# Delta recurrence: the output masks, the scaling and the clip move from VectorE to ScalarE and GpSimd

**Profile.** One profiled execution on the slowest core, in us unless ns is written; L12 is line 12 of the kernel. 1 busy time (PEld: TensorE's weight loads), 2 busy tenths in 40 slices (PEclk: granted clock), 3 DMA queues, 4 the chain that ended last, 5 costly groups with the idle time before them and its releaser, 6 DMA issues. The chain is left out here.

```text
span 9663.2 us, 109509 instructions
## 1 busy us (share of the span) xinstructions
PE 7027.6 (73%) x30368; PEld 3886.1 (40%) x30368; DVE 6509.9 (67%) x20186; ACT 2564.0 (27%) x3981; POOL 436.0 (5%) x321
## 2 busy tenths in 40 slices
PE   6999999977788996555526566565565678898596
PEld 1333333234454664333213343333343355565364
DVE  6777777752235666554799999999999468644201
ACT  3555555542112331111111111111110123222121
POOL 0000000000000000000000000000000034200202
PEclk8999999988768997776656566556555789998698
DMA  2222222211300000000000000000000000001123
GB/s 60 28 28 28 28 28 28 28 45 60 123 0 28 0 0 15 0 0 6 0 1 0 2 2 0 2 2 0 1 2 1 22 30 29 9 0 57 59 72 96
DMA packets 154184, 221.16 MB, mean 23 GB/s; under 512 B 41797, under 2 KB 108412, under 8 KB 151686
## 3 DMA queue, kind: packets, MB, share of 16 engines
q1 hardware_dynamic: 147718, 200.16, 8.9%
q0 software_dynamic: 6144, 16.79, 0.6%
HBM read 131.28 MB, written 34.47 MB: 17 GB/s over the span
## 5 line engine op out<-in xcount | busy, mean ns | idle before, releaser
L365 DVE TENSOR_REDUCE la_mx_half<-la_pM 128x1 f32<-128x512 f32 x2048 | 1329.5, 687 | 350.5 <-PE la_pM L568 345.9
L461 ACT ACTIVATE la_pt<-la_pS 128x1024 f32<-128x1024 f32 x1024 | 1024.2, 1025 | 799.8 <-PE la_pS L602 799.5
L568 PE MATMUL la_pM<-la_kS,la_qS 96*128 96x512 bf16 x2048 | 719.3, 390 | 39.9 <-DVE la_mx_half L365 19.9
L602 PE MATMUL la_pS<-la_qS,la_kS 99*128 99x512 bf16 x2048 | 612.1, 380 | 0.7
L616 PE MATMUL la_pO<-la_pt,la_v 128*17 128x512 f32 x4096 | 539.1, 598 | 0.0
L2155 PE MATMUL ds_ps<-ds_qm,ds_past 128*128 128x128 f32 x448 | 129.6, 442 | 518.8 <-issue 502.4
L1858 DVE SCALAR_TENSOR_TENSOR ds_states<-ds_states,ds_shrink,ds_update 128x256 f32<-128x256 f32 x1024 | 490.8, 479 | 0.0
L568 PEld LDWEIGHTS la_pM<-la_kS,la_qS 96*128 96x128 bf16 x2048 | 162.1, 97 | 750.4 <-DVE la_mx_half L365 672.5
L1852 DVE SCALAR_TENSOR_TENSOR ds_update<-ds_ks,ds_vs 128x256 f32 (+1 forms) x1024 | 427.2, 417 | 0.0
L1864 DVE TENSOR_REDUCE ds_peak<-ds_states 128x1 f32<-128x256 f32 x1024 | 422.9, 413 | 0.1
L2072 PE MATMUL ds_ps<-ds_wqkv,ds_xnT 128*128 128x512 f32 (+1 forms) x512 | 322.2, 772 | 30.2 <-ACT ds_xnT L1944 30.2
(11 more groups left out here) (535 smaller groups left out, 14060.2 us busy)
## 6 DMA issues: line engine op xcount, KB each, us to landing
se_eW<-in_eW SPq DMA_DIRECT2D x32, 1024.0 KB, 9.6
se_eWg<-in_eWg SPq DMA_DIRECT2D x16, 1024.0 KB, 11.6
re_w<-in_re_w SPq DMA_DIRECT2D x16, 1024.0 KB, 9.6
la_qS<-la_qp SPq DMA_DIRECT2D x128, 96.0 KB, 2.7
la_kS<-la_kp SPq DMA_DIRECT2D x128, 96.0 KB, 3.1
mw_w<-in_mw_w SPq DMA_DIRECT2D x4, 2304.0 KB, 13.6
x_sb<-in_x SPq DMA_DIRECT2D x8, 1024.0 KB, 12.0
la_qS<-la_qp SPq DMA_DIRECT2D x128, 64.0 KB, 3.1
```

The lines of the kernel that those rows point to most:

```text
L365: dve.tensor_reduce(mx_half[:, w // NPART, w % NPART // 8, w % 8 // 2, w % 2:w % 2 + 1], pM[:, bank, :], AX.X, ALU.max).then_inc(turn_take ...
L461: act.activation(pt[:, u % 4, :, :], pS[:, 2 * pr:2 * pr + 2, :], ACT.Exp).then_inc(p_ready, 1)
L568: pe.matmul(pM[:, bank, :], qS[0:QK_ROWS, place, t * P:(t + 1) * P], kS[0:QK_ROWS, place, half * HALF:(half + 1) * HALF], start=True, stop ...
L602: ins = pe.matmul(pS[:, 2 * pr + jj, :], kS[0:QK_ROWS + 3, place, kt * P:(kt + 1) * P], qS[0:QK_ROWS + 3, place, half * HALF:(half + 1) * ...
```

**Timings so far.**

| what | value |
|---|---|
| median of three runs | 9678.48 us |
| profiled execution, its own time | 9665.0 us |
| its span | 9663.2 us |
| VectorE busy over the span | 6509.9 us (67%) |
| TensorE busy over the span | 7027.6 us (73%) |
| GpSimd busy over the span | 436.0 us (5%) |
| stretch 6400 to 6800 us, inside the recurrence: VectorE busy | 389.29 us |
| the same stretch: TensorE, ScalarE, GpSimd busy | 234.71, 56.24, 0.00 us |
| a mask, VectorE, 128x512 out of PSUM, 256 of them | 684 ns median |
| the scaling, VectorE, 128x256 out of PSUM, 64 of them | 418 ns median |
| the clip, VectorE, 128x256 in SBUF, 64 of them | 287 ns median |

**Computes.**

```python
def step(state, qkv):
    q_t, k_t, v_t = qkv
    v_old = jnp.einsum('bhd,bhde->bhe', k_t, state)
    delta = jnp.clip(v_t - v_old, -CLAMP, CLAMP)
    update = jnp.clip(BETA * k_t[..., :, None] * delta[..., None, :], -CLAMP, CLAMP)
    state = state + update
    m = jnp.max(jnp.abs(state), axis=(-2, -1), keepdims=True)
    state = jnp.where(m > STATE_CAP, state * 0.9, state)
    o = jnp.clip(jnp.einsum('bhij,bhj->bhi', state, q_t), -CLAMP, CLAMP)
    return (state, o)
final_state, outs = jax.lax.scan(step, state0, (qT, kT, vT))
out = outs.transpose(1, 0, 2, 3).reshape(B, T, HIDDEN) @ Wo.T + bo
```

**Patch.** GpSimd gets a loop over the first 56 outputs. ScalarE copies the four PSUM banks into `am` as they are, and GpSimd multiplies each by the causal mask in place. ScalarE copies the sum into a new tile `unscaled`, and GpSimd multiplies it by `gains` and clips it. VectorE's steps lose these operations; it now waits once per chunk for the last product that reads `gq`, before it writes `gq` anew. The last eight outputs are done as before.

```diff
-        am, oT = sb("am", [P, 4, KC, 2, P]), sb("oT", [P, KC, P])
+        am, oT, unscaled = sb("am", [P, 4, KC, 2, P]), sb("oT", [P, KC, P]), sb("unscaled", [P, KC, P])
...
             def _(pool):
...
+                pool.wait_ge(s["past_clear"], 2)
+                for n in range((TB - 1) * B):
+                    for c in range(4):
+                        pool.wait_ge(s["am_copied"], n * 4 + c + 1)
+                        pool.tensor_tensor(am[:, c, :, :, :], am[:, c, :, :, :],
+                                           causal[:, :].unsqueeze(1).unsqueeze(1).to_broadcast([P, KC, 2, P]), ALU.mult).then_inc(s["am_ready"], 1)
+                        pool.wait_ge(s["am_ready"], n * 4 + c + 1)
+                    pool.wait_ge(s["out_copied"], n + 1)
+                    pool.tensor_tensor(oT[:, :, :], unscaled[:, :, :], gains[:, :, :], ALU.mult).then_inc(s["out_scaled"], 1)
+                    pool.wait_ge(s["out_scaled"], n + 1)
+                    pool.tensor_scalar(oT[:, :, :], oT[:, :, :], -1.0, 1.0, ALU.max, ALU.min).then_inc(s["oT_ready"], 1)
+                    pool.wait_ge(s["oT_ready"], n + 2)
...
-                        if read is not None:
-                            if 6 <= i < 10:
-                                mask(read, g, i - 6)
-                            if i == SPAN - 2:
-                                scaled_at = scaled(read, g)
-                            if i == SPAN - 1:
-                                after(scaled_at)
-                                clipped_out()
...
                 def finish(j, par, final=False):
...
+                    if not (isinstance(j, int) and j == 0):
+                        dve.wait_ge(s["gain_psum"], j * B)
                     mark(dve.tensor_tensor(gq[:, :], shrunk[:, 1:P + 1], unit[:, par, 0, :], ALU.mult))
...
+                def unmasked(r, b):
+                    n = r * B + b
+                    act.wait_ge(s["a_psum"], n + 1)
+                    for c in range(4):
+                        act.activation(am[:, c, :, :, :], ps[:, 4 + c, :].rearrange("p (m a t) -> p m a t", m=KC, a=2), ACT.Copy).then_inc(s["am_copied"], 1)
+
+                def taken(r, b):
+                    act.wait_ge(s["o_psum"], r * B + b + 1)
+                    act.activation(unscaled[:, :, :], ps[:, 3, 0:D].rearrange("p (c t) -> p c t", c=KC), ACT.Copy).then_inc(s["out_copied"], 1)
...
                     operands(u, r, 0)
+                    unmasked(r, 0)
...
                         scales(r, g)
+                        taken(r, g)
                         if g < NSPAN - 1:
                             operands(u + at, r, g + 1)
                             at += 1
                         result(r, g)
+                        if g < NSPAN - 1:
+                            unmasked(r, g + 1)
```

More of the change, by code:

```diff
@@ L1727, in delta_scan @@
                                 "norm_ready", "safe_ready", "root_ready", "prepared", "turn_psum", "turned", "dh_ready", "dtok_psum", "dtok_ready",
-                                "pre_psum", "pre_ready", "a_psum", "am_ready", "o_psum", "gain_psum", "gain_ready", "ahead_psum", "ahead_ready", "oT_ready", "out_psum", "out_seen", "x_done",
+                                "pre_psum", "pre_ready", "a_psum", "am_copied", "am_ready", "out_copied", "out_scaled", "o_psum", "gain_psum", "gain_ready", "ahead_psum", "ahead_ready", "oT_ready", "out_psum", "out_seen", "x_done",
                                 "snap_ready", "snap_out", "past_in", "step"))
@@ L1829, in clipped_out, with steps @@
                     dve.tensor_scalar(oT[:, :, :], oT[:, :, :], -1.0, 1.0, ALU.max, ALU.min).then_inc(s["oT_ready"], 1)
-                def steps(j, par, g, read=None, prep=False, end=False, final=False):
+                def steps(j, par, g, prep=False, end=False, final=False):
                     restart()
@@ L1897, in finish, with chunk @@
                     dve.sem_inc(s["dh_ready"], 1)
-                def chunk(j, par, read=None, prep=False, final=False):
+                def chunk(j, par, prep=False, final=False):
                     with nc.Fori(0, NSPAN - 1, engines=(mybir.EngineType.DVE,), hint_back_edge=True) as g:
-                        steps(j, par, g, read=read)
-                    steps(j, par, NSPAN - 1, read=read, prep=prep, end=True, final=final)
+                        steps(j, par, g)
+                    steps(j, par, NSPAN - 1, prep=prep, end=True, final=final)
                     finish(j, par, final)
@@ L1920, in _ @@
                 with hinted(dve, 0, TB // 2 - 1) as j2:
-                    chunk(j2 * 2 + 1, 1, read=j2 * 2, prep=True)
-                    chunk(j2 * 2 + 2, 0, read=j2 * 2 + 1, prep=True)
-                chunk(TB - 1, 1, read=TB - 2, final=True)
+                    chunk(j2 * 2 + 1, 1, prep=True)
+                    chunk(j2 * 2 + 2, 0, prep=True)
+                chunk(TB - 1, 1, final=True)
                 with hinted(dve, 0, B) as b:
```

**Predicted.** VectorE's serial chain was taken to bound the recurrence: 157 us comes off it, but standing behind GpSimd outweighs that by 140 us. Forecast 9820 us, slower by 1.5%, range 9690 to 9940 us; chance 0.77 slower by over 0.3%.

**Outcome.** Slower: a run takes 1.1% more time than it did.

The kernel with the change takes 9783.12 us (median of four runs, 9770.73 to 9806.39), against 9678.17 us before (median of four): a ratio of 1.0111, with a 95% interval of 1.0085 to 1.0137. It is about 105 us slower.

A forecast was written before the change was run, and what follows sets the result against it.

The forecast's parts named there:

- What bounds the stage: Delta recurrence: VectorE's serial chain, busy 389.29 of 400 us, sets the length; the output side waits for it.
- The sum: VectorE in the recurrence: masks 2.28 us plus scaling and clip about 0.5 us per output, 56 x 2.8 = 157 us off.
- What comes back: Recurrence: VectorE stands 5.3 us per output behind GpSimd, 2.5 us more than it saves, 140 us more in all.
- The row I leaned on: Earlier trace: four VectorE operations behind a 4.49 us GpSimd SBUF product took 5.21 us, against 1.38 us later.
- The term that was mis-sized: Recurrence: of 6.2 us GpSimd work per output, some 15% passes beside reductions, so VectorE stands 5.3 us.
- the saving: VectorE's steps: four masks 2.28 us, scaling and clip about 0.5 us, together 2.8 us per output.
- a guessed 0.5 us: GpSimd's clip of an output: estimated at 0.5 us of its 6.2 us of work per output.
- The strongest way to a faster kernel: Recurrence: two-input operations do not yield to GpSimd, whole 157 us comes off, 9521 us; faster by over 0.3%: chance 0.17.
- The other rival: Output side, posed after the result: ScalarE's copies, four handoffs or the `gain_psum` wait hold up the walk; no chance given.

**Why the prediction was right.**

**What bounds the stage.** I said that VectorE's walk sets the length of the recurrence and that everything taken off it counts. It does, but for the clip. With GpSimd's operations cut to one element and everything else of the change kept, the walk over the tokens, from its first operation to its last, shrank from 2841.7 to 2689.8 us, by 151.9 us, and the kernel took 0.9869 of its time before. The sum had 56 outputs x 2.8 us = 157 us.

**What comes back, and the cause.** I said that VectorE stands while GpSimd works on SBUF, and loses more than it saved. That is the cause of the slowdown. With the change the walk lasts 2949.8 us, 260 us longer than with GpSimd's operations cut to one element; with one mask product at work a 0.23 us operation of VectorE takes 1.24 us, a 0.28 us one 1.35 us. The net is 260.0 - 151.9 = 108.1 us more in the walk, and 9783.12 us for the kernel.

**What was a guess that held.** The row I leaned on showed four scalings of one SBUF tile that took 5.21 us behind a GpSimd product of 4.49 us. That operations with two SBUF inputs would stand too did not follow from it. They did: 166.4 of the 226.4 us lost beside the mask products fall on them, 60.0 on scalings. But the two kinds are not held alike. With the products replaced by clears, a scaling still took 0.66 us instead of 0.23, and two-input operations took their usual time.

**Which part.** Nearly all of it is the masks. With the masks alone on ScalarE and GpSimd the kernel takes 1.0107 times as long as before, and the walk is 100.5 us longer: four products stop VectorE for about 4.2 us where the four masks had taken 2.4 us of it. With the scaling and the clip alone moved the walk is 19.6 us longer.

**The term that was mis-sized.** I took 5.3 us of standing for an output, 85% of an estimated 6.2 us of GpSimd work, and came to 140 us. Measured, it is 4.64 us (260.0 / 56), which makes the walk 37 us shorter than I had it; the saving, 2.71 instead of 2.8 us, gives 5 us of that back. GpSimd's work is longer than I thought, 4 x 1.298 + 0.778 + 1.105 = 7.08 us for an output, but only two thirds of it hold VectorE, and these two errors partly cancel: 85% of 7.08 us would have been 6.0 us. Of the masks' 5.19 us 4.04 count; the rest passes beside the operation already running and beside operations that are not held, the reductions among them. The product by `gains` holds VectorE for 0.45 of its 0.78 us and the clip for 0.16 of its 1.1 us, where I had put a guessed 0.5 us. On the side of the saving, the masks had taken 2.40 us for an output, and scaling and clip together gave 0.31 us, not 0.5.

**The other side.** The strongest way to a faster kernel was that VectorE's operations with two SBUF inputs would not yield to GpSimd. They yield to its products. They do not yield to writes alone: with each mask product replaced by two clears, together 1.07 us long beside 1.30 us for the product, the walk is 2743.8 us and the kernel faster than before (0.9898). The section "Who interferes with whom" of the page SBUF — State Buffer in the Trainium skill states this rule, that a VectorE instruction with two SBUF inputs contends with a GpSimd instruction that reads SBUF and not with one that only writes it; for products and clears the traces agree. For the clip, which reads SBUF too, they agree only at its start: two-input operations that began within 0.26 us of it took 0.06 to 0.22 us longer, and those that began from 0.39 us on, up to its end at 1.06 us, took no longer. The same section also says of `tensor_reduce` that it never contends on this chip, and the reductions' means stayed at 411 and 278 ns beside 413 and 279 before.

The other rival, that the longer way over ScalarE and the handoffs would hold up the walk, is ruled out by the kernel with one-element operations: it keeps all of them, and its first operation of a step, `miss`, waits 55.1 us in total, just as with the full change.

**What to carry to other kernels.**

Before moving work from VectorE to GpSimd, compare what the move takes off VectorE with how long GpSimd will hold VectorE's operations for it, not with how idle GpSimd is. Here a mask cost VectorE 0.60 us, reading PSUM, and its product on GpSimd, in SBUF, stopped it for 1.01 us; that GpSimd had nothing else to do in this stage was of no use. A row of another stage in the same trace, in which VectorE stands behind a GpSimd operation, is a warning, and gave the sign here. It speaks for the kind of operation that it shows: scalings and two-input operations were held differently and reductions not at all, and a product, a clear and a clip did not hold alike.

**What the runs showed of the hardware that was not expected.**

A clip on GpSimd, with one SBUF input and a span of 1.06 us, holds VectorE's two-input operations only in its first part. Timeline with the full change:

```profile
6740.58 1.06 POOL L1768 TENSOR_SCALAR ds_oT<-ds_oT 128x256 f32<-128x256 f32 x1
6740.64 0.36 DVE L1860 TENSOR_SCALAR ds_vs<-ds_miss 128x16 f32 x1
6740.91 0.27 DVE L1862 TENSOR_REDUCE ds_seen<-ds_prod 128x8 f32<-128x128 f32 x1
6741.11 0.41 DVE L1864 SCALAR_TENSOR_TENSOR ds_update<-ds_ks,ds_vs 128x256 f32 x1
```

`update` begins and ends within the clip's 1.06 us and takes its usual 0.41 us; `vs`, at the clip's beginning, grew from 0.17 to 0.36 us. At another clip a two-input operation that began 0.04 us into it did grow, from 0.28 to 0.49 us:

```profile
6090.13 1.06 POOL L1768 TENSOR_SCALAR ds_oT<-ds_oT 128x256 f32<-128x256 f32 x1
6090.17 0.49 DVE L1884 TENSOR_TENSOR ds_prod<-ds_states,ds_ks 128x128 f32<-128x128 f32 x1
```

So it is over all 56 clips of this trace: the 46 two-input operations that began by 0.26 us into one took 0.06 to 0.22 us longer than with one-element operations, and the 88 that began from 0.39 us on did not. The scaling `vs` grew by 0.12 us also when it began 0.8 us into a clip. Why is open: the span that the profile gives for a GpSimd operation is rough, and the clip may be done with reading SBUF well before it ends. No run took the clip apart.

Nor did VectorE gain by giving the clip away. Idle time in front of a span's first step that follows `prod` is 30.2 us in the kernel before (49 times) and in that with the masks alone on GpSimd, and 40.8 or 40.9 us (56 times) in all kernels in which the clip had left VectorE. The clip had filled a gap between spans that is there without it too: it had taken 41.5 us of the walk from start to start, and with it gone the `prod` before the gap takes 43.5 us more until the next operation starts.
